# Mamba and local-attention kernel: grouped token shift, packed step products, rotary sums and norms of queries on GpSimd, reciprocal on VectorE

**Profile.** One profiled execution on the slowest core, in us unless ns is written; L12 is line 12 of the kernel. 1 busy time (PEld: TensorE's weight loads), 2 busy tenths in 40 slices (PEclk: granted clock), 3 DMA queues, 4 the chain that ended last, 5 costly groups with the idle time before them and its releaser, 6 DMA issues.

```text
span 1103.8 us, 27452 instructions
## 1 busy us (share of the span) xinstructions
PE 967.1 (88%) x10784; PEld 593.9 (54%) x10784; DVE 863.2 (78%) x1184; ACT 832.3 (75%) x1909; POOL 671.5 (61%) x513
## 2 busy tenths in 40 slices
PE   4677779799999899999999999998999999996775
PEld 1222345456555465557465646465665766665463
DVE  7776897898888877998799878996988875642543
ACT  4455777886998669886988699877879887783570
POOL 2004764688578666876567857685656777661561
PEclk9988899899999999999999999999999999998897
DMA  6000100000000100000000110010001011010010
GB/s 217 10 15 1 26 1 15 14 18 15 16 16 17 39 20 16 21 16 19 22 17 16 35 26 15 12 40 10 21 7 30 16 25 26 7 25 6 14 32 10
DMA packets 22354, 25.59 MB, mean 23 GB/s; under 512 B 2710, under 2 KB 14545, under 8 KB 22225
## 3 DMA queue, kind: packets, MB, share of 16 engines
q1 hardware_dynamic: 20783, 22.49, 7.9%
q10 hardware_dynamic: 1442, 1.34, 0.4%
HBM read 9.13 MB, written 2.10 MB: 10 GB/s over the span
## 4 chain that ended last, share of the span: by engine, by line
PE 47%; ACT 18%; issue 13%; DVE 11%; POOL 11%; ACTq 1%; POOLq 0%; DVEq 0%
PE M L1257 11%; PE YY L1257 10%; ACT prob L926 8%; PE AA L1257 8%; PE C L1257 6%; DVE scan L1073 4%; PE BB L1257 4%; POOL rn L761 4%; PE BB L1407 2%; PE BB L1395 2%; POOL rden L767 2%; PE C L1458 1%; ACT qkT L914 1%; ACT probT L895 1%; POOL kr L780 1%
## 5 line engine op out<-in xcount | busy, mean ns | idle before, releaser
L1073 DVE TENSOR_TENSOR_SCAN scan<-du,decay 128x1028 f32<-128x1028 f32 (+1 forms) x160 | 297.4, 1898 | 8.7 <-PE YY L1257 4.9
L926 ACT ACTIVATE prob<-BB,nbias,rn 128x128 f32<-128x128 f32 x472 | 208.7, 464 | 48.0 <-POOL nbias L774 47.3
L761 POOL TENSOR_TENSOR rn<-ssc,expo 128x16 f32<-128x16 f32 x64 | 212.5, 3321 | 19.8 <-ACT prob L926 15.1
L871 ACT ACTIVATE decay<-delta,negA 128x1024 f32<-128x1024 f32 (+1 forms) x160 | 153.3, 985 | 16.6 <-DVE scan L1073 12.1
L767 POOL TENSOR_TENSOR rden<-den,minus 128x8 f32<-128x8 f32 x64 | 126.5, 1976 | 49.5 <-ACT prob L926 49.5
L1257 PE MATMUL YY<-scan,diag 64*64 64x512 f32 (+1 forms) x1280 | 142.7, 538 | 15.3 <-DVE scan L1073 15.2
L1257 PE MATMUL AA<-wqkv,hT 128*128 128x512 f32 x256 | 131.4, 638 | 11.8 <-DVE qks L1148 10.2
L756 POOL TENSOR_SCALAR ssc<-ss 128x16 f32<-128x16 f32 x64 | 47.7, 745 | 91.1 <-DVE ss L1130 90.2
L1130 DVE TENSOR_REDUCE ss<-sq 128x16 f32<-128x1024 f32 x64 | 77.3, 1208 | 29.4 <-ACT sq L889 29.3
L926 ACT ACTIVATION_READ_ACCUMULATOR prob<-BB,nbias,rn 128x1 f32 x472 | 99.8, 211 | 0.0
L1162 DVE TENSOR_REDUCE nmax<-BB 128x8 f32<-128x1024 f32 x59 | 71.9, 1218 | 31.8 <-PE BB L1257 31.6
(11 more groups left out here) (158 smaller groups left out, 2062.4 us busy)
## 6 DMA issues: line engine op xcount, KB each, us to landing
v_even<-v_odd SPq DMA_DIRECT2D x96, 128.0 KB, 2.3
x<-in_x SPq DMA_DIRECT2D x6, 256.0 KB, 3.8
wqkv<-in_wqkv SPq DMA_DIRECT2D x1, 1536.0 KB
xT<-in_xT SPq DMA_DIRECT2D x6, 256.0 KB, 3.8
out<-outb SPq DMA_DIRECT2D x6, 256.0 KB, 2.6
w<-in_w SPq DMA_DIRECT2D x1, 682.0 KB
xT<-in_xT SPq DMA_DIRECT2D x4, 128.0 KB, 2.6
x<-in_x SPq DMA_DIRECT2D x4, 128.0 KB, 4.4
```

The costliest lines, as they stand in the source:

```text
L761: pool.tensor_tensor(rn[:, q % 2, :], ssc[:, :], expo[:, 0:2 * HEADS], ALU.pow).then_inc(rn_sb, 1)
L871: act.activation(decay[:, at % A_RING, both(g), 1:], delta[:, both(g), :], ACT.Exp, scale=negA[:, n:n + 1]).then_inc(decay_sb, 1)
L926: ins = act.activation(prob[:, h, :], bank_of(q, a)[:, c * P:(c + 1) * P], ACT.Exp, bias=nbias[:, q % 2, h:h + 1], scale=rn[:, q % 2, h:h ...
L1073: dve.tensor_tensor_scan(state, step, a, 0.0, ALU.add, ALU.mult).then_inc(scan_sb, 1)
```

**Old kernel.**

| what | value |
|---|---|
| median of 3 runs | 1107.11 us |
| profiled execution, its own time | 1106.03 us |
| span of the profile | 1103.8 us |
| mean granted TensorE clock | 0.967 |
| TensorE (PE) busy | 967.1 us, 88% |
| VectorE (DVE) busy | 863.2 us, 78% |
| ScalarE (ACT) busy | 832.3 us, 75% |
| GpSimd (POOL) busy | 671.5 us, 61% |
| chain that ended last | PE 47%, ACT 18%, issue 13%, DVE 11%, POOL 11% |
| ScalarE's exponentials waiting for GpSimd's bias | 51.0 us, 28 times |
| GpSimd's bias products (64) | 21.3 us |
| first scan starts | 24.24 us after the start |
| mask and rotation tables on VectorE | from 16.58 to 22.58 us |

**Computes.**

```python
# Mamba block (256 inner channels, 16 states)
u = silu(conv4(x @ in_w + in_b))
delta = softplus((u @ dt1_w + dt1_b) @ dt2_w + dt2_b)      # rank 16
A_bar = exp(delta * A)                                      # 16 rates
h_t = A_bar * h_(t-1) + expansion * B * u                   # scan along the tokens
y = (h @ C + D * u) * silu(x @ gate_w + gate_b) @ out_w + out_b
x = layernorm(x + y)
# two layers
h = shift_token(x)          # the second half of the features comes from the token before
q, k, v = split(h @ wqkv)   # 8 heads of 64
q, k = rotary_xpos(l2norm(q) * q_scale), rotary_xpos(l2norm(k) * k_scale)
o = softmax(8 * q @ k.T over the own and the previous window of 64) @ v
x = x + o @ wo
h = layernorm(shift_token(x)) @ w1 + b1
x = x + (a * gelu(g)) @ w2 + b2
```

**Change tried.**

- Token shift: one product for all tiles of a group with the identity, one with the shift matrix and one with the carry matrix for the odd tiles.
- Step products: the tokens of a group are cut in two halves. The first product writes four blocks of 32 rows, one for each half and chunk of channels, and ScalarE evacuates all of them together. The second product adds the two chunks (its weights hold the matrix twice) and reads 64 rows for each half. ScalarE's Abs and VectorE's sum for the step size read both chunks at once.
- Rotation: GpSimd adds the cosine and sine parts of queries and keys in place and multiplies both by their norms. TensorE transposes the sums; before, it added the two parts of the queries itself. The exponentials take the negated maximum as their bias and no scale.
- The inverse of the denominators is a reciprocal on VectorE instead of a power on GpSimd.
- Start: the loads are in another order and on other queues, x tiles have a semaphore for each buffer, VectorE computes the coefficients of A ahead of the first convolution, the masks and rotation tables are steps of VectorE's list, two memsets move to GpSimd.
- The lists of all five engines are new.

```diff
@@ -757,31 +765,16 @@
                 pool.wait_ge(ssc_sb, q + 1)
                 if q >= 2:
                     pool.wait_ge(qk_sb, q - 1)
-                    pool.wait_ge(prob_sb, 2 * (q - 1))
                 pool.tensor_tensor(rn[:, q % 2, :], ssc[:, :], expo[:, 0:2 * HEADS], ALU.pow).then_inc(rn_sb, 1)
-
-            def inverse(q):
-                pool.wait_ge(prob_sb, 2 * q + 2)
-                if q >= 2:
-                    pool.wait_ge(o_sb, q - 1)
-                pool.tensor_tensor(rden[:, q % 2, :], den[:, q % 2, :], minus[:, :], ALU.pow).then_inc(rden_sb, 1)
-
-            def exp_bias(q):
-                if q >= 2:
-                    pool.wait_ge(prob_sb, 2 * (q - 1))
-                pool.wait_ge(rn_sb, q + 1)
-                pool.wait_ge(max_sb, q + 1)
-                pool.tensor_tensor(nbias[:, q % 2, :], nmax[:, q % 2, :], rn[:, q % 2, 0:HEADS], ALU.mult).then_inc(nmax_sb, 1)
 
             def rotate(q):
                 pool.wait_ge(rope_mul, 2 * q + 2)
-                if q:
-                    pool.wait_ge(qkT_ps, 2 * q)
-                pool.tensor_tensor(kr[:, :], qkc[:, q % 2, 1, :], qks[:, q % 2, 1, :], ALU.add).then_inc(rope_add, 1)
+                both_qk = qkc[:, q % 2].rearrange("p a x -> p (a x)")
+                pool.tensor_tensor(both_qk, both_qk, qks[:, q % 2].rearrange("p a x -> p (a x)"), ALU.add).then_inc(rope_add, 1)
                 pool.wait_ge(rope_add, q + 1)
                 pool.wait_ge(rn_sb, q + 1)
-                pool.tensor_tensor(heads(kr[:, :]), heads(kr[:, :]),
-                                   rn[:, q % 2, HEADS:].unsqueeze(2).to_broadcast((P, HEADS, DH)),
+                all_heads = heads(both_qk)
+                pool.tensor_tensor(all_heads, all_heads, rn[:, q % 2, :].unsqueeze(2).to_broadcast((P, 2 * HEADS, DH)),
                                    ALU.mult).then_inc(qk_sb, 1)
 
             def ffn_rstd(f):
@@ -799,22 +792,24 @@
             def final_rstd(g):
                 rstd(z_rs, z_mv, z_ve, g, g + 1, z_aggr, z_var, z_rstd)
 
-            run("POOL", {"bias": bias, "mamba_rstd": mamba_rstd, "scale": scale, "rotate": rotate, "exp_bias": exp_bias, "inverse": inverse, "ffn_rstd": ffn_rstd,
+            run("POOL", {"bias": bias, "mamba_rstd": mamba_rstd, "scale": scale, "rotate": rotate, "ffn_rstd": ffn_rstd,
                          "residual": residual, "final_rstd": final_rstd})
 
 
         @block.scalar
         def _(act):
-            for dst, src, sig in [(in_w[:, :], t["in_w"], w_first), (pv[:, :], t["pv"], w_first),
-                                  (bv[:, :], t["bv"].partition_broadcast(P), w_rates),
-                                  (dt1_w[:, :, :], t["dt1_w"].rearrange("(h p) r -> p h r", h=HALF), w_step), (dt2_w[:, :], t["dt2_w"], w_step),
-                                  (prob[:, 0:4, :], t["mask"], w_rope), (rope_c[:, 0], t["rope_c"], w_rope),
-                                  (rope_s[:, 0], t["rope_s"], w_rope), (rope_c[:, 1], t["rope_c"], w_rope),
-                                  (rope_s[:, 1], t["rope_s"], w_rope)]:
-                act.dma_start(dst, src).then_inc(sig, 16)
+            def load_table(n):
+                act.add_instruction(mybir.InstLoadActFuncSet(act_func_set_id=n, name=nc.get_next_instruction_name(),
+                                                             ins=[], outs=[]))
+
+            act.dma_start(in_w[:, :], t["in_w"]).then_inc(w_first, 16)
+            act.dma_start(bv[:, 0:NST], t["bv"][0:NST].partition_broadcast(P)).then_inc(w_rates, 16)
+            load_table(EXP_AND_LN)
+            act.wait_ge(w_rates, 16)
+            act.activation(negA[:, :], bv[:, BV["A_log"]:BV["A_log"] + NST], ACT.Exp).then_inc(a_exp, 1)
+            load_table(SILU)
             act.wait_ge(zeros_ready, 1)
-            act.activation(tack[:, :], zero[:, :], ACT.Exp)
-            act.wait_ge(w_first, F_W)
+            act.wait_ge(w_cols, 16)
 
             def u_in(g):
                 if g:
...
@@ -919,12 +907,12 @@
                     act.wait_ge(pT_ps, 2 * q)
                 if q >= 2:
                     act.wait_ge(rden_sb, q - 1)
-                act.wait_ge(nmax_sb, q + 1)
+                act.wait_ge(max_sb, q + 1)
                 for a in range(2):
                     for c in range(PAIRS):
                         h = 2 * c + a
                         ins = act.activation(prob[:, h, :], bank_of(q, a)[:, c * P:(c + 1) * P], ACT.Exp,
-                                             bias=nbias[:, q % 2, h:h + 1], scale=rn[:, q % 2, h:h + 1],
+                                             bias=nmax[:, q % 2, h:h + 1],
                                              accum_out=den[:, q % 2, h:h + 1])
                     ins.then_inc(prob_sb, 1)
 
...
@@ -668,14 +666,21 @@
                 sp.dma_start(xT_s[:, 0:tok_of(g)], t["xT"][:, rows_of(g)]).then_inc(xT_in, 16)
 
             def load_x(g):
-                sp.dma_start(x1[:, g % X_RING, 0:tiles_of(g)], t["x"][rows_of(g)].rearrange("(t p) d -> p t d", p=P)).then_inc(x_in, 16)
+                sp.dma_start(x1[:, g % X_RING, 0:tiles_of(g)], t["x"][rows_of(g)].rearrange("(t p) d -> p t d", p=P)).then_inc(x_in[g % X_RING], 16)
 
             load_xT(0)
+            sp.dma_start(pv[:, :], t["pv"]).then_inc(w_cols, 16)
             sp.dma_start(gate_w[:, :], t["gate_w"]).then_inc(w_gate, 16)
+            sp.dma_start(dt1_w[:, :, :], t["dt1_w"].rearrange("(h p) r -> p h r", h=HALF)).then_inc(w_step, 16)
+            sp.dma_start(dt2_w[:, :], t["dt2_w"]).then_inc(w_step, 16)
             for dst, src in [(ident[:, :], t["ident"]), (out_w[:, :, :], t["out_w"].rearrange("(h p) n -> p h n", h=HALF))]:
                 sp.dma_start(dst, src).then_inc(w_mamba, 16)
+            sp.dma_start(bv[:, NST:], t["bv"][NST:].partition_broadcast(P)).then_inc(w_rows, 16)
             for g in range(X_RING):
                 load_x(g)
+            for dst, src in [(prob[:, 0:4, :], t["mask"]), (rope_c[:, 0], t["rope_c"]), (rope_s[:, 0], t["rope_s"]),
+                             (rope_c[:, 1], t["rope_c"]), (rope_s[:, 1], t["rope_s"])]:
+                sp.dma_start(dst, src).then_inc(w_rope, 16)
             for dst, src in [(wqkv[:, :, :], t["wqkv"].rearrange("l p n -> p l n")),
                              (wo[:, :, :, :], t["wo"].rearrange("l (c p) n -> p l c n", p=P)),
                              (shift[:, :], t["shift"]), (carry[:, :], t["carry"]),
...
-                act.activation(dt1_s[0:RANK, 0:tok_of(g)], Y[0][0:RANK, 0:tok_of(g)], ACT.Identity, bias=col("dt1_b", 0, RANK)).then_inc(d1_sb, 1)
+                n = tok_of(g) // 2
+                act.wait_ge(d1_ps, 2 * HALF * (g + 1))
+                act.activation(dt1_s[:, 0:n], Y[0][:, 0:n], ACT.Identity, bias=col("dt1_b")).then_inc(d1_sb, 1)
 
             def softplus(g):
                 load_table(EXP_AND_LN)
                 if g:
                     act.wait_ge(delta_sb, g)
-                for h in range(HALF):
-                    act.wait_ge(z_ps, HALF * g + h + 1)
-                    act.activation(th[:, ab(g, h), :], seqs(bk(Y[h], g)), ACT.Abs).then_inc(za_sb, 1)
-                act.wait_ge(za_sb, HALF * g + HALF)
+                act.wait_ge(z_ps, 2 * HALF * (g + 1))
+                act.activation(by_half(th[:, both(g), :]), z_of(g), ACT.Abs).then_inc(za_sb, 1)
+                act.wait_ge(za_sb, g + 1)
                 act.activation(th[:, both(g), :], th[:, both(g), :], ACT.Exp, scale=-1.0).then_inc(e_sb, 1)
                 act.wait_ge(e_sb, g + 1)
                 act.activation(th[:, both(g), :], th[:, both(g), :], ACT.Ln, bias=1.0).then_inc(l_sb, 1)
...
@@ -1147,6 +1136,12 @@
                 dve.tensor_tensor(dst_c, src, cos, ALU.mult)
                 dve.tensor_tensor(dst_s, src[:, :, :, ::-1, :], sin, ALU.mult).then_inc(rope_mul, 2)
 
+            def inverse(q):
+                dve.wait_ge(prob_sb, 2 * q + 2)
+                if q >= 2:
+                    dve.wait_ge(o_sb, q - 1)
+                dve.reciprocal(rden[:, q % 2, :], den[:, q % 2, :]).then_inc(rden_sb, 1)
+
             def attended(q):
                 dve.wait_ge(o_ps, q + 1)
                 dve.wait_ge(rden_sb, q + 1)
...
@@ -1310,19 +1305,28 @@
                     mm(bk(Y[h], g), gate_w[:, h * P:(h + 1) * P], bk(xT_s, g)).then_inc(g_ps, 1)
 
             def rank(g):
+
                 if g == 0:
                     pe.wait_ge(w_step, S_W)
                 pe.wait_ge(u_sb, g + 1)
                 pe.wait_ge(gate_sb, HALF * g + 1)
-                for h in range(HALF):
-                    ins = mm(Y[0][0:RANK, 0:tok_of(g)], dt1_w[:, h, :], u[:, ab(g, h), 1:], h == 0, h == HALF - 1)
-                ins.then_inc(d1_ps, 1)
+                n = tok_of(g) // 2
+                for k in range(2):
+                    for h in range(HALF):
+                        lo = (2 * k + h) * PART
+                        if SIZES[g] == 2:
+                            rhs = u[:, h * SIZES[g] + k, 1:]
```

(120 more changed lines are left out.)

491 lines of the change are left out of this document (223 added, 268 removed).

**Forecast.** The prediction took TensorE, busy 88%, to bound the middle; savings of 16, 17, 10 and about 5 us were put together at 48 us, three quarters to show, 36 us, giving 1071 us, range 1045 to 1100.

**Outcome.** Change in run time: -3.5%.

| | before | after |
|---|---|---|
| median of 4 runs each | 1107.61 us | 1068.28 us |
| ratio of the two, 95% interval | | 0.9645, 0.9602 to 0.9689 |
| span of the profiled execution | 1103.8 us | 1068.3 us |
| mean granted TensorE clock | 0.967 | 0.954 |
| first scan starts | 24.24 us | 18.14 us |

A forecast was written before the change was run, and what follows sets the result against it.

The forecast's parts named there:

- TensorE's work limits the middle, so what it saves comes back: Middle of the kernel, TensorE busy 88%: fewer transposes save about 16 us, the grouped token shift about 17 us.
- The step products save 10 us: On TensorE, the split step products can overlap in quarters and halves of the array: 10 us taken.
- The start saves 5 us: Before the first scan, mask and rotation tables leave VectorE's way and fewer loads precede ScalarE's work: about 5 us.
- ScalarE is little relieved: ScalarE, busy 75%, takes over some waits, though the exponentials no longer wait for the bias; no size given.
- The longer rotation is paid for on GpSimd and hidden: GpSimd's doubled rotation adds 2.5 us a tile, 162 us in total; inverse and bias leave, so it stays near 62% busy.
- The way to the other side: Longer rotation delays transposes and everything behind them on TensorE; half the tiles exposing 2.5 us adds 80 us, about 1150 us.
- VectorE's reciprocals: VectorE, busy 78%, gains 64 reciprocals of 0.25 us, 16 us.
- The deduction of a quarter: Over the whole kernel, three quarters of the 48 us of gains were expected to show: 36 us.

The follow-up runs named there:

- the short rotation: GpSimd sums and scales only the keys, queries' sums and norms left out, against the changed kernel: 1056.1 us with new lists, 1061.5 us with lists of before.

**Why the prediction was right in the time and not in its parts.**

The forecast was 1071 us, and the kernel takes 1068.3 us instead of 1107.6 us, 39 us less where 36 us were forecast. The direction and the size were right, but the sum that led there mis-sized several terms and left out the largest. The main cause of the result is that the norms of the queries moved to GpSimd and so left the exponentials of the softmax: without the per-row scale operand an exponential takes 380 ns instead of 464 ns, and with only that operand put back (as ones) the changed kernel takes 1094.5 us, 28 us more. Next to it stands the grouped token shift, 18 us. The gain also needs the new lists of steps, which hide the longer rotation on GpSimd: with the lists of before the changed kernel takes 1143.4 us, 38 us more than the kernel before. These runs were made on another chip, on which the kernel before takes 1105.4 us and the changed one, by the ratio of the two, 1066 us. The differences of this section are uncertain by about 6 us, where nothing else is said.

- **TensorE's work limits the middle, so what it saves comes back.** Held for the token shift: 17 us were forecast for it, and with the ten products put back the kernel takes 18 us more. The work was a little overrated: the three products take 1.29 us instead of the 1.1 us that were estimated, so about 14 us of TensorE's time go. For the transposes 16 us were forecast for eight fewer in each tile; with eight more in each tile the kernel takes 8.5 us more by the medians and 12 us more by the ratios, uncertain by about 9 us, so the size of this term stays open; ScalarE's wait for these transposes grew by 12 us.
- **The step products save 10 us.** The trace shows 2.1 us less TensorE time for each of the six groups of two sequences, 12.6 us, and less for the four small ones. No run isolates them; the term was too small if all of it shows.
- **The start saves 5 us.** The first scan starts 6.1 us earlier, at 18.14 us instead of 24.24 us. That it carries to the end was not tested.
- **ScalarE is little relieved.** This is the step that failed. The forecast saw that the exponentials lose the wait for GpSimd's bias, and did not see that they lose an operand. The lost wait brought little idle time back: ahead of the exponentials 39.4 us are left of 48.0 us, now for VectorE's row maxima and reciprocals. ScalarE's busy time fell from 832.3 to 786.6 us, and nearly all of it is in the exponentials. A busy share of 75% did not mean slack: the exponentials lie in the chain of each tile, and with the operand put back TensorE's weight loads wait 39.3 us instead of 21.7 us for the probabilities.
- **The longer rotation is paid for on GpSimd and hidden.** The passes grew from 2.53 to 4.58 us a tile, 2.05 us instead of the 2.5 us that were taken. GpSimd was forecast to stay near 62% busy and rose to 65%; the 686 us of the forecast's own sum are 64% of the time that it predicts. The wider passes cost 131 us instead of 162 us, and small instructions that the change did not widen took more, for a reason that no run shows. In the changed kernel the last pass ends ahead of the transposes nearly always: TensorE's weight loads wait for it once, 0.8 us. Yet with the sums and norms of the queries left out of GpSimd's part the kernel takes about 10 us less, so that is the price, and the sum had none but its overall deduction of a quarter.
- **The way to the other side.** The forecast named it: if half the tiles expose the longer rotation, 80 us are added. The old order of steps comes close to that. With the lists of before and all other parts of the change the kernel takes 1143.4 us, 77 us more than with the new lists and 38 us more than the kernel before; with the short rotation the old lists cost only 5 us. The forecast did not ask whether the new lists prevent this; they do.
- **VectorE's reciprocals.** 16 us were forecast for the 64 of them; they take 11.9 us, 186 ns each. What they cost in time was not isolated.
- **The deduction of a quarter.** The forecast added its gains to 48 us and took three quarters, 36 us. It was a guess without a row behind it. The parts measured, each undone alone in the changed kernel (28, 18 and 8.5 us), make 54.5 us, and less the 10 us of the rotation 44.5 us, before the step products and the start are counted. They do not add up to 39 us: each part was undone under lists that were made for the kernel with all of them, which may make each look larger than it is alone. The close hit was luck: with the operand of the exponentials put back, 11 us of the gain are left (1094.5 us against 1105.4 us), and the forecast, which did not count that operand, had 36 us.

What stays open is the value of each part in an order made for it, and so an exact split of the 39 us; the reciprocal on VectorE and the wait for the bias that went were not isolated either.

**What to carry to other kernels.**

Count the operands of the small instructions that come in hundreds, and not only the instructions: 86 ns off each of 512 exponentials was worth 28 us on an engine that was busy 75%. When a step grows on an engine with time to spare, look at what stands ahead of it and behind it in the fixed orders; the same operations took 1066 or 1143 us by the order alone, and the waits for the grown step told which. Test a change together with the order made for it, and test the order with the step made short again, before calling either of them the cause.

**What the runs showed of the hardware.**

- A power with exponent -1 of 8 values for each partition took 1976 ns on GpSimd in the mean, in the kernel before; the reciprocal of the same values took 186 ns on VectorE. The power of 16 values takes 3.3 us, longer than an addition over 1024 columns (2.5 us) on the same engine:

```profile
L768 POOL TENSOR_TENSOR rn<-ssc,expo 128x16 f32<-128x16 f32 x64 | 214.0, 3344 | 5.3
```

- A per-row scale operand costs 86 ns in each exponential, even where its values are all one.
- A product over 64 columns starts every 0.22 us with 128 by 128 weights in fp32 in the kernel before, while one over 256 columns takes 0.43 to 0.54 us in the changed one. Four times the columns cost two to two and a half times the time.
